# Last two cross-attention steps reordered around batch 0, and registers read once a loop step

## The chip, the cores and the metric

The kernel runs on one core of a Trainium2 chip. It is one launch; its time is the device time of that core in microseconds (us), the median of several executions. A core has TensorE (matmul, with its weight loads shown apart as PEld), VectorE (DVE), ScalarE (ACT), GpSimd (POOL) and SyncE (SP, which here only issues DMAs). Each engine runs its own queue in order; queues meet through semaphores alone.

## The reference

A decoder layer on x of 4 batches x 128 tokens x 512: cross-attention to 2048 context rows a batch (16 heads of 32), self-attention whose intermediate values are clamped into 0..1, and an expert-choice feed-forward block with 8 experts. Cut to what the change touches:

```
x = x + xattn(layernorm(x), ctx_1024, fside, mask)       # cross attention, softmax over unmasked keys
#   q = t @ Wq.T + bq;  k, v = split(mem @ Wkv.T + bkv)
#   out = softmax(q.k * scale + bias + pad) @ v @ Wout.T + bout
x = x + attn(layernorm(x), Wq, bq, Wk, bk, Wv, bv, Wo, bo)
#   v = clamp(h @ Wv.T + bv);  clamp on q, k, scores, probabilities, outputs
x = x + ffn(layernorm(x), gate_w, w1, w2)
```

`mask` is True on the rows at a batch's end, and True means that a key takes part; the rest is skipped. Each batch has at most 16 chunks of 128 context rows, most of which hold no such key.

## The kernel before

**Numbers.** Products of float32 are made of three matmuls of rounded parts: high x high, low x high, high x low. So a tensor that is multiplied is first turned on TensorE, its high part copied out by ScalarE (`transposed` there, into `tr_hi`) and its low part made by VectorE (`transposed` there, into `tr_lo`).

**Cross-attention** goes over a list of the chunks that hold a key in use, made at the start on the chip: `table` holds for each step t the chunk's number and its batch, and the number of steps, `last`. Here there are 11 steps: chunk 0 by itself, a loop of four trips with an odd and an even chunk each, then `prev` and `last`, written out. Which batch a step belongs to is known only at run time, so VectorE reads it from `table` into a register (`chunk_b`, line 299) and uses it to address the running maximum, the running sums and the running output of that batch (`running`, line 1032).

In a step TensorE writes the scores of all 16 heads into the four banks of `ps`; VectorE takes the maximum in two halves (`maximum`), ScalarE the exponentials in four groups of four heads (`exponents`, each with its sum), TensorE turns each group back into `ps` (`turn_probs`), VectorE and ScalarE copy them out, TensorE multiplies by the values (`values`), ScalarE copies the result, TensorE turns it (`turn_values`, into `po[:, 1]`, bank 7), and VectorE adds it to the running output in the next step (`add_values`). Keys and values of the following chunks are projected by TensorE in between (`key_terms`, `v_project`).

**After the cross-attention of a batch** its output is normalised (`reciprocals`, `attended`), turned (`turn_batch(1, b)`), projected by the output weights (`cross_terms`, `cross_project`), added to x (`cross_sum`), its mean and variance taken (`statistics`), the inverse root made by GpSimd (`shifts`), x normalised by ScalarE (`normed_cross`), turned (`turn_batch(2, b)`) and projected to the self-attention's values (`values_project`), then queries and keys. All of that for batches 0 to 2 is woven by hand into the steps `prev` and `last`: the order of every engine is the order of the code, and the bank of each product is set in the tables `TURN_BANKS`, `V2_BANKS` and `CROSS_BANKS` (banks 0 to 3 are `ps`, 4 `pk`, 5 `pv`, 6 and 7 `po`).

The lines that matter most: on TensorE 1734 to 1785, on VectorE 1095 to 1220, on ScalarE 688 to 717, on GpSimd 415 to 421. After that come the self-attention, the gate and the eight experts, whose weights are streamed in.

Of the kernel before, what the change touches and what calls it, by code (L numbers as in the profile page):

```python
# [6 lines left out]
ALU = mybir.AluOpType  # L7
# [8 lines left out]
P = 128  # L16
# [23 lines left out]
def decoder_layer(nc, x, ctx_t, key_bias, key_mask, wq, wk, wv, bv, wo, bo, bias_cols,  # L40
                  sq, sk, sv, sbv, so, sbo, gate, w1, w2, out):
    with ExitStack() as ctx:
# [211 lines left out]
        TURN_BANKS = [[6, 7, 5, 3], [6, 5, 6, 7], [0, 5, 1, 2], [4] * 4, [7, 2, 3, 1]]  # L254
        V2_BANKS = [3, 0, 1, 4]
# [156 lines left out]
        def _(pool):  # L412
            g = nc.gpsimd

            def shifts(n):

                for b in range(B):
                    pool.wait_ge(var_ok, n * B + b + 1)
                    g.tensor_tensor(rstd[:, b:b + 1], rstd[:, b:b + 1], minus_half[:, b:b + 1], ALU.pow).then_inc(rstd_ok, 1)  # L419
                    pool.wait_ge(rstd_ok, n * B + b + 1)  # L420
                    g.tensor_tensor(shift[:, b:b + 1], aggr[:, b, 0:1], rstd[:, b:b + 1], ALU.mult).then_inc(shift_ok, 1)
# [150 lines left out]
        def _(act):  # L572
# [133 lines left out]
            normed_cross(0)  # L706
            turned_out(last + 1)
            transposed(2, 0)
# [183 lines left out]
        def _(dve):  # L892
# [9 lines left out]
            def statistics(b, negate=False):  # L902
                link(v.bn_stats(stats[:, b], x_s[:, b]))
                link(v.bn_aggr(aggr[:, b], stats[:, b]))
                if negate:
                    negated_mean(b)
                v.tensor_scalar(rstd[:, b:b + 1], aggr[:, b, 1:2], EPS_LN, None, ALU.add).then_inc(var_ok, 1)  # L907

            def negated_mean(b):

                link(v.tensor_scalar(aggr[:, b, 0:1], aggr[:, b, 0:1], -1.0, None, ALU.mult))

            def normed_batch(b, done):
                dve.wait_ge(rstd_ok, b + 1)
                v.tensor_scalar(norm[:, b], x_s[:, b], aggr[:, b, 0:1], rstd[:, b:b + 1],
                                ALU.add, ALU.mult).then_inc(done, 1)
# [24 lines left out]
            statistics(0, True)  # L941
            dve.wait_ge(in_x[1], 16)
            statistics(1, True)
# [4 lines left out]
            statistics(2, True)  # L948
            dve.wait_ge(in_x[3], 16)
            statistics(3, True)  # L950
# [24 lines left out]
            def v_evacuate(t, odd):  # L975

                dve.wait_ge(v_mm, t + 1)
                v.tensor_tensor(v_s[:, odd].rearrange("p (j g) d -> p j g d", j=STRIPS)[:, :, :, 0:DH],
# [86 lines left out]
            def add_values(t, n):  # L1065

                st = running(state, t)
# [4 lines left out]
            def add_sums(t):  # L1072

                row = running(total, t)
# [20 lines left out]
            def odd_chunk(t):  # L1095
                nm = running(neg_max, t)
# [6 lines left out]
                add_values(t - 1, t)  # L1103
# [4 lines left out]
                rescale(t, running(state, t))  # L1108
                add_sums(t)

            def even_chunk(t):
                nm = running(neg_max, t)
# [4 lines left out]
                add_values(t - 1, t)  # L1117
# [3 lines left out]
                rescale(t, running(state, t))  # L1121
                turned_probs(t, 2)
                add_sums(t)

            dve.wait_ge(in_bv, 16)
            nm = running(neg_max, 0)
            maximum(0, nm, 0)
            maximum(0, nm, 1)
            v_evacuate(0, 0)
# [7 lines left out]
            rescale(0, running(state, 0))  # L1137
            turned_probs(0, 2)
            add_sums(0)
# [15 lines left out]
            add_values(prev - 1, prev)  # L1155
# [6 lines left out]
            transposed(1, 1)  # L1162
            rescale(prev, running(state, prev))
            add_sums(prev)
# [5 lines left out]
            def cross_output(b):  # L1170
                cross_sum(b)
                dve.wait_ge(o_out, b + 1)
                statistics(b, True)


            nm = running(neg_max, last)
            maximum(last, nm, 0)
            maximum(last, nm, 1)
            moved_maxima(last, nm)
            add_values(prev, last)  # L1180
            dve.wait_ge(total_ok, last)
            dve.wait_ge(summed, last)
            reciprocals(2, 3)
            attended(2)
            dve.wait_ge(pv_mm, last)
            turned_probs(last, 0)
            dve.wait_ge(biased_ok, B)
            cross_sum(0)
            transposed(1, 2)
            dve.wait_ge(pt_mm, 4 * last + 3)  # L1190
            v.tensor_copy(big_b[:, 2 * KC:3 * KC].rearrange("p h k -> p (h k)"), ps[:, 2]).then_inc(pt_dve, 1)
            dve.wait_ge(o_out, 1)
            statistics(0, True)
            rescale(last, running(state, last))
            add_sums(last)
            cross_output(1)
            transposed(2, 0)
            add_values(last, last + 1)
            dve.wait_ge(total_ok, last + 1)
            dve.wait_ge(summed, last + 1)  # L1200
# [945 lines left out]
```

## Time and profile before

| | us |
|---|---|
| median of 3 runs | 449.63 (449.61 to 449.63) |
| the profiled execution, its own time | 449.42 |
| its span in the trace | 447.7 |
| PE busy | 431.1 (96%) |
| PEld busy | 353.4 (79%) |
| DVE busy | 366.5 (82%) |
| ACT busy | 309.9 (69%) |
| POOL busy | 107.3 (24%) |

Times in the trace are counted from the span's start. A row of the timeline has the start, the duration, the engine, the line and operation, the tile written and those read, and in brackets how long the engine sat idle before it and what ended that. Instructions of an engine can overlap a little, since an instruction's row ends with its last write. Register, branch and semaphore instructions of an engine's sequencer (DVEq for VectorE's) are not counted as busy; they show in the view by source line. The stages are: start to 45 us, the loop over chunks 45 to 128, `prev` 128 to 139, `last` with what is woven in 139 to 160, self-attention and gate to 242, experts to the end.

### The profile page before, as it was taken

To read this page: it belongs to the slowest core of one execution; us is meant where nothing else is said; L and a number is where in the kernel's file an instruction comes from. 1 tells how busy PE (TensorE), PEld (TensorE's weight loads), DVE (VectorE), ACT (ScalarE), POOL (GpSimd) and SP (SyncE) were. 2 spreads that over 40 slices of the span, in tenths; PEclk is the share of its full clock that TensorE was granted. 3 is DMA by queue.
4 is the path that set the end of the run, shared out by engine and by line. 5 is a ranking of instruction groups with operands and counts; after the bars stand their busy time and mean duration, and the time that the engine had idled before them with its cause. 6 is when DMAs were issued, how large, how long until landed. Compare 5 with 4: busy or idle time off the path is not lost.

```text
span 447.7 us, 9700 instructions
## 1 busy us (share of the span) xinstructions
PE 431.1 (96%) x3359; PEld 353.4 (79%) x3361; DVE 366.5 (82%) x514; ACT 309.9 (69%) x635; POOL 107.3 (24%) x135
## 2 busy tenths in 40 slices
PE   8999999999998889999989999999999999999995
PEld 3788889898976679877768787878788787878794
DVE  7878878788887876868888998998989898998872
ACT  4746686868676534667366878878877778787852
POOL 7172000000010119100142430505050321405002
PEclk9999999999999999999999999999999999999999
DMA  8990201010007520700000699999999999999002
GB/s 274 386 344 19 49 3 47 0 47 0 0 2 236 187 93 2 281 3 3 1 1 1 247 386 387 386 387 387 376 327 340 339 321 341 327 354 319 28 1 94
DMA packets 43104, 82.04 MB, mean 183 GB/s; under 512 B 2629, under 2 KB 3782, under 8 KB 43078
## 3 DMA queue, kind: packets, MB, share of 16 engines
q1 hardware_dynamic: 41814, 81.09, 51.5%
q10 hardware_dynamic: 1264, 0.59, 0.5%
q8 instruction: 17, 0.28, 0.3%
q14 instruction: 9, 0.07, 0.1%
HBM read 80.57 MB, written 1.10 MB: 182 GB/s over the span
## 4 chain that ended last, share of the span: by engine, by line
PE 87%; DVE 7%; ACT 2%; DMA 2%; issue 1%; DVEq 1%; SPq 1%; ACTq 0%
PE po L1989 19%; PE pk L1989 12%; PE pv L1989 10%; PE ps L1528 4%; PE ps L1612 4%; PE pv L1509 4%; PE pv L1493 3%; PE po L2015 3%; PE pk L1509 3%; PE pv L1528 3%; PE ps L1673 3%; PE pk L1493 3%; PE po L1625 2%; PE ps L1605 2%; PE po L1528 2%; DMA ctx_s<-in_ctx_t 2%
## 5 line engine op out<-in xcount | busy, mean ns | idle before, releaser
L1423 DVE TENSOR_TENSOR w_lo<-att_w,w_hi 128x2048 fp32r<-128x2048 f32 x60 | 138.0, 2309 | 21.3 <-ACT w_hi L834 21.3
L834 ACT CAST w_hi<-att_w 128x2048 fp32r<-128x2048 f32 x60 | 115.3, 1921 | 15.4 <-PE po L1989 15.4
L589 ACT ACTIVATE big_a<-ps,negm 128x128 f32<-128x128 f32 x176 | 62.3, 396 | 3.9 <-DVE negm L1044 3.8
L1989 PE MATMUL po<-w_hi,ht_hi 128*128 128x512 f32 (+1 forms) x128 | 50.0, 391 | 0.0
L1989 PE MATMUL po<-w_hi,ht_lo 128*128 128x512 f32 (+1 forms) x128 | 48.7, 380 | 0.0
L1989 PE MATMUL po<-w_lo,ht_hi 128*128 128x512 f32 (+1 forms) x128 | 48.6, 380 | 0.0
L589 ACT ACTIVATION_READ_ACCUMULATOR big_a<-ps,negm 128x1 f32 x176 | 41.4, 235 | 0.0
L1041 DVE TENSOR_REDUCE mc<-ps 128x8 f32<-128x1024 f32 x22 | 26.9, 1221 | 10.1 <-PE ps L1605 9.4
L557 POOL CAST back_now<-state 128x128 fp32r (+1 forms) x8 | 8.6, 1074 | 94.4 <-PE ps L2034 87.5
L1989 PEld LDWEIGHTS po<-w_hi,ht_lo 128*128 128x128 f32 x128 | 24.0, 188 | 5.0
L1989 PEld LDWEIGHTS po<-w_lo,ht_hi 128*128 128x128 f32 x128 | 24.1, 188 | 4.4
L1989 PEld LDWEIGHTS po<-w_hi,ht_hi 128*128 128x128 f32 x128 | 24.0, 188 | 4.5
L1612 PE MATMUL ps<-ident,big_a 128*128 128x128 f32 x176 | 25.6, 274 | 0.9 <-ACT big_a L589 0.9
L1989 PE MATMUL pk<-w_hi,xin_hi 128*128 128x512 f32 x64 | 26.2, 409 | 0.0
L1989 PE MATMUL pv<-w_hi,xin_hi 128*128 128x512 f32 x64 | 25.9, 405 | 0.0
L551 POOL COPY x_now<-qk 128x512 f32 x7 | 16.3, 2323 | 38.2 <-PE pv L1989 38.2
L1989 PE MATMUL pk<-w_hi,xin_lo 128*128 128x512 f32 x64 | 25.3, 395 | 0.0
L1989 PE MATMUL pk<-w_lo,xin_hi 128*128 128x512 f32 x64 | 25.2, 394 | 0.0
L1989 PE MATMUL pv<-w_lo,xin_hi 128*128 128x512 f32 x64 | 25.2, 394 | 0.0
L1989 PE MATMUL pv<-w_hi,xin_lo 128*128 128x512 f32 x64 | 25.2, 394 | 0.0
L479 POOL COPY q_now<-qk 128x512 f32 x10 | 6.2, 615 | 79.3 <-PE ps L1605 79.3
L419 POOL TENSOR_TENSOR rstd<-rstd,minus_half 128x1 f32<-128x1 f32 x12 | 6.6, 553 | 74.4 <-DVE rstd L907 70.9
(427 smaller groups left out, 1092.8 us busy)
## 6 DMA issues: line engine op xcount, KB each, us to landing
att_w<-in_w SPq DMA_DIRECT2D x64, 1024.0 KB, 7.7
ctx_s<-in_ctx_t SPq DMA_DIRECT2D x6, 256.0 KB, 3.2
att_w<-in_ctx_t SPq DMA_DIRECT2D x5, 256.0 KB, 2.7
x_s<-in_x SPq DMA_DIRECT2D x4, 256.0 KB, 3.6
att_w<-in_wk SPq DMA_DIRECT2D x1, 1024.0 KB, 7.6
att_w<-in_wq SPq DMA_DIRECT2D x1, 1024.0 KB, 9.9
att_w<-in_wv SPq DMA_DIRECT2D x1, 1024.0 KB, 12.2
att_w<-in_sv SPq DMA_DIRECT2D x1, 1024.0 KB, 14.9
```

Of the source, the lines that this page charges most:

```text
L551: g.tensor_copy(x_now[:], now).then_inc(x_now_ok, 1)
L589: ins = a.activation(big_a[:, h], ps[:, c, g * P:(g + 1) * P], ACT.Exp, bias=negm[:, h:h + 1], accum_out=sums[:, h:h + 1])
L834: a.copy(w_hi[:, i % SLOTS], att_w[:, i]).then_inc(hi_ok, 1)
L1041: v.tensor_reduce(mc[:, hs], ps[:, 2 * half:2 * half + 2].rearrange("p c (g k) -> p (c g) k", k=P), AX.X, ALU.max).then_inc(loop_dve, 1)
L1423: v.tensor_tensor(w_lo[:, i % SLOTS], att_w[:, i], w_hi[:, i % SLOTS], ALU.subtract).then_inc(lo_ok, 1)
L1493: ins = mm((pk, pv)[half][:, g * 2 * P:(g + 1) * 2 * P], w[:, k, at:at + P], c[:, k], start=n == 0 and g == 0 and k == 0, stop=n == 2 and ...
L1509: ins = mm((pv, pk)[odd][:], c[:, k], w[:, 1, k], start=k == 0 and i == 0, stop=k == KC - 1 and i == 2, skip_group_check=True)
L1528: ins = mm(dst, l, r, start=n == 0, stop=n == len(pairs) - 1, skip_group_check=True)
L1612: ins = nc.tensor.transpose(ps[:, c, g * P:(g + 1) * P], big_a[:, c * KC + g], ident[:])
L1673: ins = mm(banks[g], w[:, 2, k, g * P:(g + 1) * P], t[:, k], start=first and k == 0, stop=end and k == KC - 1, skip_group_check=True)
L1989: ins = mm(dst, l, r, start=start and i == 0, stop=i == len(terms) - 1, skip_group_check=True)
L2015: ins = nc.tensor.transpose(po[:, 1, c * P:(c + 1) * P], h_s[:, q % 2, c * P:(c + 1) * P], ident[:])
```

## The change

**Registers.** `running` no longer reads the batch itself. Each loop trip reads three batch numbers at its top (of the step before, the odd and the even step) in place of one read at each use; the steps `prev` and `last` have theirs read right after the loop; chunk 0 needs none, as its batch is 0.

**Order.** On VectorE batch 0's cross output is added to x (`cross_sum(0)`) and batch 1's low part made (`transposed(1, 1)`) before the last chunk's maximum, batch 0's statistics stand between the two halves of that maximum, and batch 0's turned x (`transposed(2, 0)`) and its values (`values_out(0)`) come inside the last softmax. ScalarE normalises batch 0 between the second and the third group of exponentials. TensorE turns batch 0 and makes its value product in two halves around the last `turn_probs`, and puts three quarters of batch 2's cross product behind the turn of the last values. The value product of batch 0 goes to bank 7, so that `turn_values` waits until VectorE has taken it out; the running chunks' values move to slots 2 and 3 of `v_s`, since slot 0 is now filled earlier. In chunk 0 the value evacuation moves between the halves of the maximum.

**Small operations.** `reciprocals` has three operations instead of four. `statistics` gives the variance first and negates the mean without waiting; both count on `var_ok`, and its readers wait for the counts.

```diff
-        TURN_BANKS = [[6, 7, 5, 3], [6, 5, 6, 7], [0, 5, 1, 2], [4] * 4, [7, 2, 3, 1]]
-        V2_BANKS = [3, 0, 1, 4]
+        TURN_BANKS = [[6, 7, 5, 3], [6, 5, 6, 7], [4, 5, 1, 2], [4] * 4, [7, 2, 3, 1]]
+        V2_BANKS = [7, 0, 1, 4]
...
             exponents(prev, 3)
+            turned_last(prev)
             transposed(1, 1)
-            turned_last(prev)
             turned_out(last)
             exponents(last, 0)
             exponents(last, 1)
+            normed_cross(0)
             rescaling(last)
             exponents(last, 2)
+            transposed(2, 0)
+            exponents(last, 3)
             transposed(1, 2)
-            exponents(last, 3)
             turned_second(last)
             turned_last(last)
-            normed_cross(0)
             turned_out(last + 1)
-            transposed(2, 0)
...
+            def variance_and_mean(b):
+
                 v.tensor_scalar(rstd[:, b:b + 1], aggr[:, b, 1:2], EPS_LN, None, ALU.add).then_inc(var_ok, 1)
-
-            def negated_mean(b):
-
-                link(v.tensor_scalar(aggr[:, b, 0:1], aggr[:, b, 0:1], -1.0, None, ALU.mult))
+                v.tensor_scalar(aggr[:, b, 0:1], aggr[:, b, 0:1], -1.0, None, ALU.mult).then_inc(var_ok, 1)
...
-            def running(tensor, t):
-
-                b = chunk_b(dve, t)
+            def running(tensor, b):
+
                 return tensor[:, bass.ds(b, 1)].rearrange("p a n -> p (a n)")
...
-                link(v.tensor_scalar(norm_c[:, now], neg_max[:, now], 0.1 * MASKED, None, ALU.is_lt))
-                link(v.tensor_tensor(total[:, now], norm_c[:, now], total[:, now], ALU.mult))
+                link(v.scalar_tensor_tensor(total[:, now], neg_max[:, now], 0.1 * MASKED, total[:, now], ALU.is_lt, ALU.mult))
                 link(v.reciprocal(total[:, now], total[:, now]))
-                ins = v.tensor_tensor(norm_c[:, now], norm_c[:, now], total[:, now], ALU.mult)
+                ins = v.scalar_tensor_tensor(norm_c[:, now], neg_max[:, now], 0.1 * MASKED, total[:, now], ALU.is_lt, ALU.mult)
...
             maximum(0, nm, 0)
+            v_evacuate(0, 0)
             maximum(0, nm, 1)
-            v_evacuate(0, 0)
...
             with dve.Fori(1, prev, 2) as t:
-                odd_chunk(t)
-                even_chunk(t + 1)
-
+                before, odd_b, even_b = chunk_b(dve, t - 1), chunk_b(dve, t), chunk_b(dve, t + 1)
+                odd_chunk(t, odd_b, before)
+                even_chunk(t + 1, even_b, odd_b)
+
+            before, prev_b, last_b = chunk_b(dve, prev - 1), chunk_b(dve, prev), chunk_b(dve, last)
             dve.wait_ge(total_ok, prev)
             reciprocals(0, 1)
-            nm = running(neg_max, prev)
+            nm = running(neg_max, prev_b)
             maximum(prev, nm, 0)
...
+            dve.wait_ge(biased_ok, B)
+            cross_sum(0)
+            transposed(1, 1)
+            nm = running(neg_max, last_b)
+            maximum(last, nm, 0)
+            dve.wait_ge(o_out, 1)
+            statistics(0)
+            maximum(last, nm, 1)
+            moved_maxima(last, nm)
+            add_values(running(state, prev_b), last)
+            dve.wait_ge(total_ok, last)
+            dve.wait_ge(summed, last)
+            reciprocals(2, 3)
+            attended(2)
+            cross_sum(1)
+            dve.wait_ge(pv_mm, last)
+            turned_probs(last, 0)
+            transposed(2, 0)
+            dve.wait_ge(pt_mm, 4 * last + 3)
+            v.tensor_copy(big_b[:, 2 * KC:3 * KC].rearrange("p h k -> p (h k)"), ps[:, 2]).then_inc(pt_dve, 1)
+            rescale(last, running(state, last_b))
+            transposed(1, 2)
+            dve.wait_ge(o_out, 2)
+            statistics(1)
+            add_sums(last, running(total, last_b))
             dve.wait_ge(in_sb, 32)
             values_out(0)
+            add_values(running(state, last_b), last + 1)
+            dve.wait_ge(total_ok, last + 1)
+            dve.wait_ge(summed, last + 1)
+            reciprocals(3, 4)
+            attended(3)
+            transposed(2, 1)
...
             turn_values(last)
-            cross_terms(1, (1, 2))
+            cross_terms(1, (1, 2, 3))
             turn_probs(last, 0)
             turn_probs(last, 1)
-            cross_terms(1, (3,))
+            pe.wait_ge(o_out, 1)
+            turn_batch(2, 0)
             turn_batch(1, 2)
             turn_probs(last, 2)
+            pe.wait_ge(tr_lo_ok[2], 1)
+            pe.wait_ge(summed, last)
+            values_terms(0, (0, 1))
+            turn_probs(last, 3)
+            values_terms(0, (2, 3))
             pe.wait_ge(tr_lo_ok[1], 3)
-            pe.wait_ge(o_out, 1)
-            cross_terms(2, (0, 1))
-            turn_probs(last, 3)
-            cross_terms(2, (2, 3))
             values(last, 0, at_end=True)
-            turn_batch(2, 0)
+            cross_terms(2, (0,))
+            pe.wait_ge(v2_out, 1)
             turn_values(last + 1)
-            values_project(0)
+            cross_terms(2, (1, 2, 3))
             turn_batch(2, 1)
```

`values_terms(b, ks)` is new on TensorE: the same twelve matmuls as `values_project(b)`, those of the quarters `ks` alone, with the last one counting on `v2_mm`.

VectorE's queue at the top of the loop, before (`TENSOR_LOAD table` is the read of a register, `ISA` and `REGISTER_ALU` are its address, its bounds and the branch's counting, `mc` the maxima):

```order
L1142 UNCONDITIONAL_BRANCH
L1142 ISA
L300 TENSOR_LOAD table
L300 ISA x2
L1039 REGISTER_ALU
L1041 TENSOR_REDUCE mc<-ps 128x8
```

and after:

```order
L1139 UNCONDITIONAL_BRANCH
L1139 ISA
L300 TENSOR_LOAD table
L300 ISA x3
L300 TENSOR_LOAD table
L300 ISA x3
L300 TENSOR_LOAD table
L300 ISA x2
L1039 REGISTER_ALU
L1041 TENSOR_REDUCE mc<-ps 128x8
```

Two more reads stand between the branch and the odd chunk's first maximum.

TensorE's queue in the last softmax from its second turn of probabilities on, before (`norm` to `po` is batch 2's attention output turned, `tr_hi` with L1719 the cross product):

```order
L1612 MATMUL ps<-ident,big_a 128x128 x4
L1719 MATMUL pv<-w_hi,tr_hi 128x512
L1719 MATMUL pv<-w_lo,tr_hi 128x512
L1719 MATMUL pv<-w_hi,tr_lo 128x512
L1521 MATMUL po<-ident,norm 128x128 x4
L1610 REGISTER_ALU
L1612 MATMUL ps<-ident,big_a 128x128 x4
L1719 MATMUL pk<-w_hi,tr_hi 128x512
```

and after (`norm` to `pk` is batch 0's normalised x turned, L1734 its value product):

```order
L1612 MATMUL ps<-ident,big_a 128x128 x4
L1521 MATMUL pk<-ident,norm 128x128 x4
L1521 MATMUL po<-ident,norm 128x128 x4
L1610 REGISTER_ALU
L1612 MATMUL ps<-ident,big_a 128x128 x4
L1734 MATMUL po<-w_hi,tr_hi 128x512
```

The last quarter of batch 1's cross product left this place, batch 0's turn came in ahead of batch 2's, and batch 0's value product stands where batch 2's cross product stood.

VectorE's queue at the last chunk's maxima, before:

```order
L1041 TENSOR_REDUCE mc<-ps 128x8
L1043 REGISTER_ALU
L1044 ISA
L1044 SCALAR_TENSOR_TENSOR negm<-mc,neg_max 128x8
L1048 ISA
L1049 TENSOR_TENSOR mdiff<-negm,neg_max 128x16
```

and after, from the first half on (`stats` to `aggr` are batch 0's statistics):

```order
L1044 SCALAR_TENSOR_TENSOR negm<-mc,neg_max 128x8
L904 BN_STATS stats<-x_s 128x6
L905 BN_AGGR aggr<-stats 128x2
L910 TENSOR_SCALAR rstd<-aggr 128x1
L911 TENSOR_SCALAR aggr<-aggr 128x1
L1041 TENSOR_REDUCE mc<-ps 128x8
```

Four operations on batch 0 came in between the two halves.

## Rows read from the trace of the kernel before

**Rows 1.** View by stretches: start and end, length, then PE's busy time.

```profile
45.00:127.90 82.90, 82.58 (x993) 72.67 (x992) 66.68 (x133) 63.28 (x294) 5.35 (x9) 1.00 0.08 20
139.30:160.00 20.70, 16.32 (x115) 12.03 (x112) 17.24 (x42) 13.15 (x44) 2.74 (x6) 1.00 0.57 204
```

**Rows 2.** Timeline, VectorE, from trip 3's end to trip 4's first maximum.

```profile
103.77 0.69 DVE L1063 COPY big_b<-ps 128x512 f32<-128x512 f32 x1 [0.27 <-PE ps L1612]
...
104.50 0.18 DVE L1075 TENSOR_TENSOR total<-total,alpha 128x16 f32 x1
...
106.29 1.23 DVE L1041 TENSOR_REDUCE mc<-ps 128x8 f32<-128x1024 f32 x1 [1.33 <-PE ps L1605]
```

**Rows 3.** Timeline, ScalarE and TensorE, trip 4's odd chunk: exponentials and turns.

```profile
107.86 0.37 ACT L589 ACTIVATE big_a<-ps,negm 128x128 f32<-128x128 f32 x1
...
113.14 0.44 ACT L589 ACTIVATE big_a<-ps,negm 128x128 f32<-128x128 f32 x1
...
113.26 1.12 PE L1612 MATMUL ps<-ident,big_a 128*128 128x128 f32 x8
```

**Rows 4.** View of line 300, VectorE's sequencer, at trips 4 and 2.

```profile
L300 DVEq TENSOR_LOAD <-table x1: 315/315/315, 105.4 to 105.4; - x1
...
L300 DVEq SEQ_ASSERT  x1: 23/23/23, 106.0 to 106.0; - x1
...
L300 DVEq SEQ_ASSERT  x1: 23/23/23, 64.7 to 64.7; - x1
```

**Rows 5.** Timeline, VectorE, first maxima of trips 2 and 3.

```profile
64.83 1.23 DVE L1041 TENSOR_REDUCE mc<-ps 128x8 f32<-128x1024 f32 x1 [1.49 <-PE ps L1605]
...
85.56 1.23 DVE L1041 TENSOR_REDUCE mc<-ps 128x8 f32<-128x1024 f32 x1 [1.32 <-PE ps L1605]
```

**Rows 6.** Timeline, maxima of `prev` and `last`, and what stands ahead.

```profile
126.55 0.17 DVE L1086 TENSOR_TENSOR norm_c<-norm_c,total 128x16 f32<-128x16 f32 x1
127.37 1.23 DVE L1041 TENSOR_REDUCE mc<-ps 128x8 f32<-128x1024 f32 x1 [0.65 <-PE ps L1605]
...
137.24 1.07 PE L1605 MATMUL ps<-att_w,q_now 32*128 32x128 f32 x32
...
139.10 1.23 DVE L1041 TENSOR_REDUCE mc<-ps 128x8 f32<-128x1024 f32 x1 [0.64 <-issue]
```

**Rows 7.** Views of lines 308 and 300: two reads in a row.

```profile
L308 DVEq TENSOR_LOAD <-table x1: 310/310/310, 28.9 to 28.9; - x1
...
L300 DVEq TENSOR_LOAD <-table x1: 302/302/302, 29.5 to 29.5; - x1
```

**Rows 8.** Timeline, TensorE: a group behind a turn, in chunk 0 and later.

```profile
34.38 0.60 PE L1612 MATMUL ps<-ident,big_a 128*128 128x128 f32 x4
35.43 1.19 PE L1493 MATMUL pv<-w_hi,wk_hi 128*128 128x256 f32 x8 [0.45 <-DVE v_s L978]
...
149.17 0.60 PE L1612 MATMUL ps<-ident,big_a 128*128 128x128 f32 x4
149.53 0.48 PE L1719 MATMUL pk<-w_hi,tr_hi 128*128 128x512 f32 x1
```

**Rows 9.** Timeline, TensorE, in the last softmax and behind it.

```profile
145.61 0.66 PE L1521 MATMUL po<-ident,norm 128*128 128x128 f32 x4 [0.62 <-DVE norm L1093]
...
151.09 1.08 PE L1625 MATMUL po<-big_b,v_s 128*32 128x128 f32 x32
...
152.88 0.66 PE L1633 MATMUL po<-ident,att_w 128*128 128x128 f32 x4
...
159.24 0.50 PE L1528 MATMUL ps<-w_hi,tr_hi 128*128 128x512 f32 x1 [1.15 <-DVE tr_lo L921]
```

**Rows 10.** Timeline, batch 0's statistics and normalisation.

```profile
148.13 0.69 DVE L903 BATCH_NORM_STATS2 stats<-x_s 128x6 f32<-128x512 f32 x1
148.85 0.18 DVE L904 BATCH_NORM_AGGREGATE aggr<-stats 128x2 f32<-128x6 f32 x1
149.06 0.15 DVE L911 TENSOR_SCALAR aggr<-aggr 128x1 f32<-128x1 f32 x1
...
150.85 0.82 ACT L624 ACTIVATE norm<-x_s,shift,rstd 128x512 f32<-128x512 f32 x1 [0.46 <-POOL shift L421]
```

More of the change, by code:

```diff
@@ L947, in _ @@
             dve.wait_ge(in_x[2], 16)
-            statistics(2, True)
+            statistics(2)
             dve.wait_ge(in_x[3], 16)
-            statistics(3, True)
+            statistics(3)
             dve.wait_ge(place_mm, 1)
@@ L1070, in add_values, with add_sums @@
                 v.tensor_tensor(st, st, po[:, 1], ALU.add).then_inc(summed, 1)
-            def add_sums(t):
-                row = running(total, t)
+            def add_sums(t, row):
                 v.tensor_tensor(row, row, alpha[:], ALU.mult).then_inc(loop_dve, 1)
@@ L1093, in attended, with odd_chunk @@
                 v.tensor_tensor(natural(norm[:, b]), natural(state[:, b]), by_head(norm_c[:, b]), ALU.mult).then_inc(normed[1], 1)
-            def odd_chunk(t):
-                nm = running(neg_max, t)
+            def odd_chunk(t, b, before):
+                nm = running(neg_max, b)
                 maximum(t, nm, 0)
@@ L1102, in odd_chunk @@
                 split_pair(t + 2)
-                add_values(t - 1, t)
+                add_values(running(state, before), t)
                 v_evacuate(t + 1, 0)
@@ L1107, in odd_chunk, with even_chunk @@
                 turned_probs(t, 2)
[L1108 to L1112, printed above, removed]
+                rescale(t, running(state, b))
+                add_sums(t, running(total, b))
+            def even_chunk(t, b, before):
+                nm = running(neg_max, b)
                 maximum(t, nm, 0)
@@ L1116, in even_chunk @@
                 moved_maxima(t, nm)
-                add_values(t - 1, t)
+                add_values(running(state, before), t)
                 pair_keys(t + 1, 1)
@@ L1154, in _ @@
             transposed(1, 0)
-            add_values(prev - 1, prev)
+            add_values(running(state, before), prev)
             dve.wait_ge(summed, prev)
@@ L1161, in _ @@
             turned_probs(prev, 2)
-            transposed(1, 1)
-            rescale(prev, running(state, prev))
-            add_sums(prev)
+            rescale(prev, running(state, prev_b))
+            add_sums(prev, running(total, prev_b))
             def cross_sum(b):
@@ L1172, in cross_output @@
                 dve.wait_ge(o_out, b + 1)
[L1173 to L1200, printed above, removed]
-            reciprocals(3, 4)
-            attended(3)
-            cross_output(2)
-            transposed(2, 1)
-            transposed(1, 3)
-            split_att(3)
-            cross_output(3)
-            transposed(2, 2)
+                statistics(b)
             def values_out(b):
@@ L1214, in values_out @@
                 v.tensor_scalar(dst, dst, LO, HI, ALU.max, ALU.min).then_inc(v2_out, 1)
+            dve.wait_ge(biased_ok, B)
[4 more added lines that the diff above has]
+            dve.wait_ge(o_out, 1)
+            statistics(0)
+            maximum(last, nm, 1)
[14 more added lines that the diff above has]
+            dve.wait_ge(o_out, 2)
+            statistics(1)
+            add_sums(last, running(total, last_b))
             dve.wait_ge(in_sb, 32)
             values_out(0)
+            add_values(running(state, last_b), last + 1)
[4 more added lines that the diff above has]
+            transposed(2, 1)
+            cross_sum(2)
+            transposed(1, 3)
+            dve.wait_ge(o_out, 3)
+            statistics(2)
+            split_att(3)
+            cross_output(3)
+            transposed(2, 2)
             values_out(1)
@@ L1354, in _ @@
             dve.wait_ge(gate_sum_ok, 1)
+            dve.wait_ge(var_ok, 6 * B)
             for b in range(B - 1):
@@ L1727, in cross_project, with values_terms @@
                 project(2, b, banks[CROSS_BANKS[b]], o_mm)
+            def values_terms(b, ks):
+                now = slice(b * T, (b + 1) * T)
+                for k in ks:
+                    for i, (t, w) in enumerate(((tr_hi, w_hi), (tr_hi, w_lo), (tr_lo, w_hi))):
+                        ins = mm(banks[V2_BANKS[b]], t[:, k, now], w[:, 3, k], start=k == 0 and i == 0,
+                                 stop=k == KC - 1 and i == 2, skip_group_check=True)
+                if KC - 1 in ks:
+                    ins.then_inc(v2_mm, 1)
             def values_project(b):
```

36 lines of the change are left out of this document (16 added, 20 removed).

## The prediction

> **What bounds the kernel now.** The view by stretches comes first: in the loop over chunks TensorE is busy 82.58 of 82.90 us, and in the last softmax 16.32 of 20.70 [rows 1]. So 4.38 us are open to the reordering of the last two steps, and nearly nothing in the loop. But a busy TensorE is not one with time to spare, so the next view is the timeline of the loop's turn, followed from one chunk's scores to the next. In an odd chunk the chain is closed: VectorE's first maximum starts at 106.29, released by the scores [rows 2]; the first exponential follows at 107.86, the sixteenth starts at 113.14, and TensorE turns the last probabilities right after it, inside a group of eight from 113.26 that takes 1.12 [rows 3]. The reader is to see that scores, maximum, sixteen exponentials and turn leave no slack: whatever delays the first maximum of an odd chunk delays TensorE by the same. The third view is VectorE's own sequencer, whose register work is not counted as busy. Ahead of that maximum stand the loop's branch and one read of a register, whose last step starts at 106.0 in trip 4 and at 64.7 in trip 2 [rows 4]. In trip 2 the maximum starts at 64.83 [rows 5], so it can follow 0.13 after that step. At the loop's turn the read is therefore already within 0.00 (trip 2) to 0.16 us (trip 4) of deciding.
>
> **Registers read once a step.** Before, each read stands just ahead of its use. After, three stand together at the top of the loop, ahead of the odd chunk's first maximum, and serve both chunks. What one costs: an operation behind a read starts 0.82 after the one ahead of it (126.55 to 127.37), and a second place shows the same idle time, put down to issue, in front of the maximum at 139.10 [rows 6]; of the 0.82 about 0.10 is the spacing that two operations have anyway, so 0.72. Two reads in a row at the start of the kernel have their loads at 28.9 and 29.5, some 0.6 apart [rows 7]; there the address is fixed, in the loop a step works it out first. Bounds 0.64 to 0.82, taken 0.72.
> The reads that go from the loop were hidden, but for the one between the last copy of probabilities and the sums: 103.77 to 104.50 is 0.73 [rows 2], where the copy's 0.69 lets the next start after about 0.60, so the sums come 0.14 earlier. Two reads are added where none is hidden: 2 x 0.72 = 1.44. So the maximum can start 0.13 - 0.14 + 1.44 = 1.43 after the old read's last step: at 66.13 against 64.83 in trip 2 and at 107.43 against 106.29 in trip 4. Trip 2 loses 1.30, trips 3 and 4, which start 20.73 apart [rows 2, 5], 1.14 each: in all 3.6. What hid the first read is the scores' time on TensorE, and that cover is used up. With 0.64 the loss is 3.1, with 0.82 it is 4.2. In an even chunk VectorE waits for the scores anyway, and nothing is gained. The Trainium skill (Runtime: NRT & Kernel Launch, Instruction fetch mechanics) puts a register load, there from HBM, at about 200 ns; by that the two would cost 0.4 and the three trips together 0.5. The loads 0.6 apart speak against it [rows 7].
>
> **The start.** The value evacuation of chunk 0 moves ahead of the second maximum. TensorE's group at 35.43 waited for it; behind a turn the next group can start 0.36 later (149.17 to 149.53), here 34.74, so TensorE gains 0.70 [rows 8]. Then chunk 1's first maximum meets the three reads, and ScalarE's copy of the values stands ahead of its exponentials; both leave about 0.37. Bounds 0 and 0.70, taken 0.37, as the maximum is again what ends last.
>
> **Chunk prev.** Its maximum waits for three reads, which now stand ahead of the reciprocals, in place of one, less one small operation (0.21 apart, as 148.85 to 149.06 [rows 10]) and the 0.14: 1.44 - 0.35 = +1.09. Its sixteenth exponential moves as much; about 0.15 of that was spare, and the scores of the last chunk come 0.9 later. Against that, the last chunk's maximum stood 0.7 behind the scores' end (137.24 + 1.07, maximum at 139.10 [rows 6]) because of a read, and that read is gone: it starts at 139.3. The two nearly cancel. Adding batch 0 up and batch 1's low part now stand ahead of this maximum, and are done by 139.2.
>
> **The last softmax**, walked from 139.3. The first eight exponentials run 140.9 to 143.6. Between the two maxima VectorE now has batch 0's statistics (0.72 to the aggregate, then small ones [rows 10], about 1.2 in all): the second maximum, and with it batch 2's normalisation, comes later, and TensorE turns batch 2 at 146.0 (before 145.61 [rows 9]). GpSimd's power and shift lie under the first eight exponentials. ScalarE's normalisation, 0.82 [rows 10], starts at 143.6 and moves the other eight exponentials to 144.4 to 147.7. VectorE adds batch 1 up, copies probabilities and takes batch 0's low part at 147.1 to 147.8: until then TensorE waits some 1.2. From 147.9 it has work without a hole: half of batch 0's value product, the last turn, the other half, so that the last chunk's values start at 151.3 (before 151.09 [rows 9]). Three of batch 2's matmuls cover ScalarE's copy. The new wait for the value bank, which the turn of the values overwrites, ends at 152.8, ahead of that turn at 153.1 (before 152.88 [rows 9]); queued behind the wait are that turn and all that follows on TensorE. Nine matmuls and the turn of batch 1 reach 156.0; batch 3's turn follows its normalisation at 156.1 (three operations instead of four save 0.21 there), and batch 1's low part, which goes over ScalarE and VectorE, is there at 157.8. Then batch 1's value product starts, at 159.24 before [rows 9] and with the same work done: a gain of 1.45. Twelve matmuls of batch 0 were put into the old waits; about half of that comes back as the waits at 146.7 and 156.5. Bounds 0.9 (three hand-overs 0.2 later each) and 2.2 (both waits 0.4 shorter). What follows to the end is TensorE's own chain and moves with it.
>
> **Edits at nothing.** The mean negated without a wait, the two counts a batch that GpSimd waits on, slots 2 and 3 for the values and the other banks lie under TensorE's work; without that cover each statistics would give 0.2. GpSimd's added wait holds only its shift.
>
> **Sum**, against the profiled execution's 449.42, which stands 0.21 under the median 449.63: -0.37 + 3.6 - 1.45 = +1.8, so 451.2 for a profiled run and **451.4** for the median.
>
> **Rivals.** (1) The reads cost the maximum nothing, because the sequencer runs ahead while VectorE waits for the scores. For it: in trip 4 the scores still come 0.16 after the read. Against it: a read starts only once the operation before it has been let go, as the 0.82 shows [rows 6]. It decides if the maximum at the loop's turn still starts within 0.1 of the scores' end. Then the start keeps 0.7, the loop loses nothing, and the last maximum comes 0.9 earlier: -0.7 - 1.45 - 0.9 = -3.1, 446.5, faster. By the 200 ns of the Trainium skill (Runtime: NRT & Kernel Launch, Instruction fetch mechanics) it would be about 447.4. (2) The last softmax gives twice as much: the two waits that stay (1.2 and 1.3) come from a walk whose hand-overs are good to 0.2 each. At 2.9 the time is 449.63 - 0.37 + 3.6 - 2.9 = 450.0, no change. (3) It gives nothing: if VectorE brings batch 0's values out 1.7 later than 152.8, TensorE waits there one for one, as only 0.3 is spare: 449.63 - 0.37 + 3.6 = 452.9.
>
> **How the numbers follow.** A measurement tells about 0.2% (0.9 us) from no change. Forecast 0.68, its own range 450.6 to 452.3; rival 1 0.09, rival 2 0.13, rival 3 0.10. Faster 0.09, same 0.13, slower 0.78. The range 449.6 to 452.7 takes in the forecast with the bounds of the reads (0.5 less, 0.6 more), rival 2 and part of rival 3, and leaves rival 1 out.
>
> **What would show it.** After the change the odd chunk's first maximum should start about 1.2 behind the scores' end in trips 2 to 4, with issue ahead of it; a trip should take 21.9 instead of 20.73; and TensorE should show waits for exponentials there. The last chunk's maximum should start 10.9 after chunk prev's, not 11.7, and batch 1's value product 18.5 after that maximum, not 20.1. If the trips still take 20.7, the price of the reads is wrong and the kernel is faster; if they do take 21.9 and the last softmax gives over 2.5, it is a draw.

## The result and the profile after

| | before | after |
|---|---|---|
| median of 10 runs each, us | 449.62 | 450.72 |
| ratio, with its 95% interval | | 1.0026 (1.0018 to 1.0034) |
| the profiled execution: its time, its span, us | 449.42, 447.7 | 450.63, 448.9 |

The kernel is 1.1 us slower. In the profiled executions the difference is 1.2, of which 0.1 is there before chunk 0's scores; the rest is found in the rows below.

**The loop.** The view by stretches of the kernel after, with the columns of [rows 1], over the same two stretches of the program:

```profile
44.42:131.04 86.62, 84.19 (x996) 73.35 (x996) 65.71 (x132) 63.89 (x295) 4.61 (x8) 1.00 0.07 19
142.01:160.86 18.85, 16.54 (x139) 12.62 (x132) 15.20 (x37) 12.53 (x44) 1.50 (x4) 1.00 0.61 223
```

TensorE's idle time in the loop was 82.90 - 82.58 = 0.32 in [rows 1] and is now 86.62 - 84.19 = 2.43. In the last softmax it was 20.70 - 16.32 = 4.38 and is now 2.31. The first stretch ends at the same operation of VectorE, by which TensorE has now got some 0.9 further in its work, so idle time alone is no measure of the loss; the maxima are the better clock. The chain that ended last, over the loop's stretch, by line, first of before and then of after:

```profile
by line: PE ps L1612 17.4%; PE pv L1493 14.8%; PE pv L1509 14.4%; PE pk L1493 13.8%; PE pk L1509 13.4%; PE po L1625 9.7%; PE ps L1605 8.6%; PE po L1633 4.2%; PE ps L1600 3.5%; issue 0.4%
```

```profile
by line: ACT big_a L590 25.7%; PE pv L1493 14.1%; PE pk L1509 9.6%; PE ps L1612 9.2%; DVEq L300 7.7%; DVE mc L1041 7.1%; issue 7.0%; PE po L1625 4.7%; PE pk L1493 4.4%; PE ps L1605 4.1%; PE po L1633 2.0%; PE ps L1600 1.5%; DVE negm L1044 0.
```

Before, the chain through the loop is TensorE alone. After, it goes through ScalarE's exponentials, VectorE's maximum and, with 7.7%, the register reads of line 300. The timeline of VectorE shows where it starts; of after, as in [rows 2, 5]:

```profile
65.37 1.23 DVE L1041 TENSOR_REDUCE mc<-ps 128x8 f32<-128x1024 f32 x1 [2.40 <-PE ps L1605]
...
86.95 1.23 DVE L1041 TENSOR_REDUCE mc<-ps 128x8 f32<-128x1024 f32 x1 [2.35 <-PE ps L1605]
...
105.13 0.69 DVE L1063 COPY big_b<-ps 128x512 f32<-128x512 f32 x1 [0.53 <-PE ps L1612]
...
108.53 1.23 DVE L1041 TENSOR_REDUCE mc<-ps 128x8 f32<-128x1024 f32 x1 [2.35 <-PE ps L1605]
```

The first maxima of trips 2 to 4 are 21.58 apart (before 20.73), and each starts 0.95 to 1.00 behind the end of its scores, where the prediction has about 1.2. What stands in front of the maximum at 86.95 is shown by the chain in order of time (start, length, what; the three loads and the maximum):

```profile
84.83 0.31 DVEq L300
...
85.54 0.30 DVEq L300
...
86.25 0.30 DVEq L300
...
86.95 1.24 DVE mc L1041
```

Three loads, 0.71 apart, and the maximum 0.70 behind the last. And TensorE now waits for an exponential in front of the odd chunk's last turn, where [rows 3] have no wait; in trip 3:

```profile
94.37 0.66 PE L1612 MATMUL ps<-ident,big_a 128*128 128x128 f32 x4 [0.63 <-ACT big_a L590]
```

**Chunk prev.** Three reads stand in front of the reciprocals, the maximum follows at 130.51; the negation behind it takes 0.51 where it takes 0.17 elsewhere:

```profile
129.92 0.18 DVE L1081 SCALAR_TENSOR_TENSOR total<-neg_max,total 128x16 f32<-128x16 f32 x1 [2.14 <-issue]
...
130.51 1.23 DVE L1041 TENSOR_REDUCE mc<-ps 128x8 f32<-128x1024 f32 x1
131.88 0.51 DVE L1044 SCALAR_TENSOR_TENSOR negm<-mc,neg_max 128x8 f32<-128x8 f32 x1
132.31 1.21 DVE L1041 TENSOR_REDUCE mc<-ps 128x8 f32<-128x1024 f32 x1
```

Beside it, GpSimd normalises batch 0's output and copies queries:

```profile
130.74 1.08 POOL L492 TENSOR_TENSOR norm<-state,norm_c 128x512 f32<-128x512 f32 x1 [11.13 <-DVE norm_c L1083]
131.76 0.61 POOL L480 COPY q_now<-qk 128x512 f32 x1
```

**The last softmax.** TensorE, of after: its waits, the turn of the last values at 155.54, which doesn't wait, batch 1's value product at 160.10 (159.24 in [rows 9]) and the turn of batch 2's normalised x:

```profile
135.62 0.47 PE L1719 MATMUL pk<-w_hi,tr_hi 128*128 128x512 f32 x1 [0.98 <-DVE tr_lo L922]
...
148.44 0.66 PE L1521 MATMUL po<-ident,norm 128*128 128x128 f32 x4 [0.68 <-DVE norm L1090]
...
150.23 0.50 PE L1734 MATMUL po<-w_hi,tr_hi 128*128 128x512 f32 x1 [0.70 <-DVE tr_lo L922]
...
155.54 0.63 PE L1633 MATMUL po<-ident,att_w 128*128 128x128 f32 x4
...
160.10 0.51 PE L1528 MATMUL ps<-w_hi,tr_hi 128*128 128x512 f32 x1 [0.89 <-DVE tr_lo L922]
...
166.08 0.66 PE L1521 MATMUL ps<-ident,norm 128*128 128x128 f32 x4
```

The last chunk's maximum is at 141.81 (139.10 in [rows 6]). The turn at 166.08 is 0.51 behind the start of the matmul ahead of it (165.57) where 0.23 is the spacing: a hole of 0.28 that before did not have. What made it late is on GpSimd, whose power took 2.59 beside a weight split on VectorE:

```profile
162.32 2.59 POOL L419 TENSOR_TENSOR rstd<-rstd,minus_half 128x1 f32<-128x1 f32 x1 [8.44 <-DVE aggr L911]
164.99 0.19 POOL L422 TENSOR_TENSOR shift<-aggr,rstd 128x1 f32<-128x1 f32 x1
```

```profile
162.22 2.28 DVE L928 TENSOR_TENSOR w_lo<-att_w,w_hi 128x2048 fp32r<-128x2048 f32 x1
```

From one maximum to the next the 1.1 us add up like this (after less before, in us; the predicted ones are those of the prediction's walk):

| stretch | predicted | measured |
|---|---|---|
| chunk 0's scores to trip 1's first maximum | -0.37 | -0.33 |
| trip 2, trip 3, trip 4 | +1.30, +1.14, +1.14 | +0.77, +0.85, +0.85 |
| to chunk prev's first maximum | +1.09 | +0.90 |
| from there to the last chunk's | -0.89 | -0.43 |
| to batch 1's value product | -1.65 | -1.85 |
| from there to the end | 0 | +0.34 |
| sum | +1.8 | +1.1 |

### The profile page after: what moved, and what is told of

Read it like the earlier page. It is cut to its first block, busy times and chain, and to the rows that moved or that the text cites. A ratio compares the mean times of both kernels' runs of the same rounds, so it can differ in the third digit from the quotient of the medians.

```text
span 448.9 us, 9619 instructions
## 1 busy us (share of the span) xinstructions
PE 431.3 (96%) x3361; PEld 353.6 (79%) x3361; DVE 362.9 (81%) x510; ACT 309.4 (69%) x635; POOL 108.5 (24%) x135
## 4 chain that ended last, share of the span: by engine, by line
PE 74%; DVE 11%; ACT 7%; issue 3%; DVEq 2%; DMA 2%; POOL 1%; SPq 0%; ACTq 0%
PE po L2002 19%; PE pk L2002 12%; PE pv L2002 10%; ACT big_a L590 5%; PE po L2028 3%; PE ps L1528 3%; PE pv L1493 3%; DVE mc L1041 3%; PE pv L1528 3%; PE ps L1673 3%; PE ps L1612 2%; PE po L1528 2%; DVEq L300 2%; PE pk L1509 2%; DMA ctx_s<-in_ctx_t 2%
## 5 line engine op out<-in xcount | busy, mean ns | idle before, releaser
L419 POOL TENSOR_TENSOR rstd<-rstd,minus_half 128x1 f32<-128x1 f32 x12 | 8.7, 725 | 70.5 <-DVE aggr L911 70.5
L1612 PEld LDWEIGHTS ps<-ident,big_a 128*128 128x128 f32 x176 | 20.7, 140 | 5.8 <-ACT big_a L590 3.4
```

The costliest lines, as they stand in the source:

```text
L1612: ins = nc.tensor.transpose(ps[:, c, g * P:(g + 1) * P], big_a[:, c * KC + g], ident[:])
```

## The experiments

Theory 1 is the prediction's: reads that stand ahead of an odd chunk's first maximum are the loss, the rest of the change is a gain. Its rival, theory 2: the loss lies in something else that the change did to the loop, its turn or the values' new slots. Two smaller questions came from the trace: whether GpSimd and VectorE hold each other up, and what freed the start. The ratios are against the kernel before on the same chip, whose median there was 449.66 beside the first four runs and 449.43 beside the others.

**1. Each read back at its use**, in the loop, in chunk 0 and in the last two steps.

```diff
-            def running(tensor, b):
+            def running(tensor, t):
+                b = chunk_b(dve, t)
...
-                before, odd_b, even_b = chunk_b(dve, t - 1), chunk_b(dve, t), chunk_b(dve, t + 1)
-                odd_chunk(t, odd_b, before)
-                even_chunk(t + 1, even_b, odd_b)
+                odd_chunk(t, t, t - 1)
+                even_chunk(t + 1, t + 1, t)
...
-            before, prev_b, last_b = chunk_b(dve, prev - 1), chunk_b(dve, prev), chunk_b(dve, last)
+            before, prev_b, last_b = prev - 1, prev, last
```

> The changed kernel with each batch number read again ahead of its use, in the loop and in the last two steps; all else as changed. Theory 1 (the reads that stand ahead of the odd chunk's first maximum are the loss): trips go back from 21.58 to 20.73, three times 0.85 = 2.55; trip 1 gives back 0.36 of the start's gain, chunk prev 0.90; the reads that return in the last softmax cost 0 to 0.7. So 446.9 to 447.6 against 450.7, and 2.0 to 2.7 under the kernel before. Theory 2 (the loss is in the loop's turn itself or in the values' new slots, not in the count of reads ahead of the maximum): trips stay at 21.58 and the time within 0.5 of 450.7.

447.16, ratio 0.9943 (0.9926 to 0.9959). The first maxima of trips 3 and 4 and of `prev` on VectorE:

```profile
84.91 1.23 DVE L1042 TENSOR_REDUCE mc<-ps 128x8 f32<-128x1024 f32 x1 [1.32 <-PE ps L1605]
...
105.63 1.23 DVE L1042 TENSOR_REDUCE mc<-ps 128x8 f32<-128x1024 f32 x1 [1.33 <-PE ps L1605]
...
126.37 1.23 DVE L1042 TENSOR_REDUCE mc<-ps 128x8 f32<-128x1024 f32 x1 [0.65 <-PE ps L1605]
```

Trips take 20.72 again, and `prev`'s maximum is 20.74 behind trip 4's instead of 21.98. The values' slots and the whole new order of the last two steps are still in, so theory 2 falls for them. It also measures the reordering alone: from the last chunk's maximum to the end it takes 307.85 us, against 308.60 before and 307.09 after. The reads that are back in this stretch cost 0.76, a little over the expected 0.7.

**2. The registers alone, on the kernel before.** The loop's and the last steps' reads as in the change, and chunk 0 without reads; the order of the work stays that of before.

```diff
             with dve.Fori(1, prev, 2) as t:
-                odd_chunk(t)
-                even_chunk(t + 1)
+                before, odd_b, even_b = chunk_b(dve, t - 1), chunk_b(dve, t), chunk_b(dve, t + 1)
+                odd_chunk(t, odd_b, before)
+                even_chunk(t + 1, even_b, odd_b)
 
+            before, prev_b, last_b = chunk_b(dve, prev - 1), chunk_b(dve, prev), chunk_b(dve, last)
```

> The kernel before with the registers' part of the change alone: three reads at the top of a trip, three behind the loop, none in chunk 0. Theory 1: trips 21.58, +2.55; trip 1 +0.4 to 0.9; chunk prev +0.9; the read in front of the last chunk's maximum and one in the last softmax go, -0.7 to -1.3. So 452.0 to 453.3 against 449.6. Theory 2: if the loss is in the slots or in the reordering, 448.3 to 449.6.

451.83, ratio 1.0043 (1.0027 to 1.0059), a little under the expected range. Its maxima of trips 3 and 4:

```profile
86.59 1.22 DVE L1040 TENSOR_REDUCE mc<-ps 128x8 f32<-128x1024 f32 x1 [2.34 <-PE ps L1604]
...
108.18 1.23 DVE L1040 TENSOR_REDUCE mc<-ps 128x8 f32<-128x1024 f32 x1 [2.35 <-PE ps L1604]
```

21.59 apart: the whole loss of the loop comes with the registers. From the last chunk's maximum to the end it takes 307.69, 0.91 less than before, though the order there is the old one: reads stood on the path in the last softmax as well. The range was missed at the start, where 0.4 to 0.9 of loss was expected: trip 1's maximum comes 0.5 earlier than before, since TensorE's wait there is gone without the move of the evacuation (run 8).

**3. The loop's three reads apart.**

```diff
-                before, odd_b, even_b = chunk_b(dve, t - 1), chunk_b(dve, t), chunk_b(dve, t + 1)
-                odd_chunk(t, odd_b, before)
-                even_chunk(t + 1, even_b, odd_b)
+                odd_b = chunk_b(dve, t)
+                odd_chunk(t, odd_b)
+                even_chunk(t + 1, chunk_b(dve, t + 1), odd_b)
...
                 split_pair(t + 2)
+                before = chunk_b(dve, t - 1)
                 add_values(running(state, before), t)
```

> The changed kernel with the loop's three reads apart: the odd chunk's ahead of its maximum, that of the step before ahead of adding the values, the even chunk's ahead of its own maximum. The last two steps as changed. Theory 1: trips 20.6 to 20.75, 2.55 back and 0.36 in trip 1: 447.8. Theory 2: 450.7, as the number of reads per trip is the same three.

447.63, ratio 0.9946 (0.9931 to 0.9960). Trips take 20.72:

```profile
85.10 1.23 DVE L1041 TENSOR_REDUCE mc<-ps 128x8 f32<-128x1024 f32 x1 [1.47 <-PE ps L1606]
...
105.82 1.23 DVE L1041 TENSOR_REDUCE mc<-ps 128x8 f32<-128x1024 f32 x1 [1.47 <-PE ps L1606]
```

The number of reads in a trip is the same three; only their place differs, and the 2.5 us are back. With the same number of reads, the place decides.

**4. Two more reads at the top.**

```diff
                 before, odd_b, even_b = chunk_b(dve, t - 1), chunk_b(dve, t), chunk_b(dve, t + 1)
+                again, more = chunk_b(dve, t - 1), chunk_b(dve, t)
```

> The changed kernel with two more reads, unused, at the top of a trip. Theory 1, with every read at 0.66 to 0.70 and nothing left to hide it: trips 22.9 to 23.0, four trips 5.3 to 5.6 longer, 456.0 to 456.3. By a price of 0.2 a read 452.3. Theory 2: within 0.5 of 450.7.

455.81, ratio 1.0134 (1.0119 to 1.0148). The maxima of trips 3 and 4:

```profile
91.34 1.23 DVE L1041 TENSOR_REDUCE mc<-ps 128x8 f32<-128x1024 f32 x1 [3.58 <-issue]
...
114.17 1.23 DVE L1041 TENSOR_REDUCE mc<-ps 128x8 f32<-128x1024 f32 x1 [3.59 <-issue]
```

A trip takes 22.83, 1.25 more for two reads: 0.62 each, under the expected 0.66 to 0.70. In VectorE's sequencer a trip's five loads stand with seven steps of address and bounds, the three of the kernel after with five: the added reads show no address step of their own. So the price is of the reads themselves, and it adds up one for one.

**5. VectorE's weight split held until GpSimd's shift.**

```diff
             statistics(2)
+            dve.wait_ge(shift_ok, 7)
             split_att(3)
```

> The changed kernel, with VectorE's third weight split (2.28 us, two operands) held until GpSimd has made batch 2's shift. Theory A (GpSimd's power took 2.59 instead of 0.55 because VectorE's split ran beside it): the power takes 0.55, ScalarE's normalisation of batch 2 starts 2.0 earlier, TensorE's turn of it follows the matmuls without the hole of 0.28 in front of 166.08, and the split is still done before the sum at 166.0: 0.28 to 0.35 less, 450.4. Theory B (the 2.59 is the power's own): it stays, the split then ends near 167.5, batch 3's sum comes 1.5 later and the time is up to 1.5 longer.

449.91, ratio to before 1.0011 (1.0000 to 1.0022). GpSimd's power and VectorE's split:

```profile
161.72 0.55 POOL L419 TENSOR_TENSOR rstd<-rstd,minus_half 128x1 f32<-128x1 f32 x1 [8.44 <-DVE aggr L911]
```

```profile
162.57 2.29 DVE L928 TENSOR_TENSOR w_lo<-att_w,w_hi 128x2048 fp32r<-128x2048 f32 x1 [0.87 <-POOL shift L422]
```

The power takes 0.55, and from the last chunk's maximum to the end it is 306.78 instead of 307.09. So the 2.59 was not the power's own: theory A. Of the 0.8 by which the median is under that of the kernel after, this accounts for 0.31; in the profiled execution the rest lies ahead of chunk 0's scores (28.35 for 28.90).

**6. The reads of the last steps behind the reciprocals.**

```diff
-            before, prev_b, last_b = chunk_b(dve, prev - 1), chunk_b(dve, prev), chunk_b(dve, last)
             dve.wait_ge(total_ok, prev)
             reciprocals(0, 1)
+            before, prev_b, last_b = chunk_b(dve, prev - 1), chunk_b(dve, prev), chunk_b(dve, last)
```

> The changed kernel with the three reads after the loop placed behind the reciprocals instead of ahead of them. Theory A (the negation behind chunk prev's first maximum took 0.51 instead of 0.17 because GpSimd's normalisation product of 1.08 ran beside it): the first maximum stays within 0.1 of 130.51, the product is over before the negation, which takes 0.17; second maximum 0.34 earlier, 450.4. Theory B (the 0.51 comes from the reads or from the maximum): 0.51 stays and the time too. Either way the reads keep their full price, as nothing else lies in front of the maximum.

450.48, ratio to before 1.0016 (1.0005 to 1.0027). GpSimd's product and VectorE's maximum and negation:

```profile
129.03 1.08 POOL L492 TENSOR_TENSOR norm<-state,norm_c 128x512 f32<-128x512 f32 x1 [9.03 <-DVE norm_c L1083]
```

```profile
130.94 1.22 DVE L1041 TENSOR_REDUCE mc<-ps 128x8 f32<-128x1024 f32 x1 [2.06 <-issue]
132.30 0.17 DVE L1044 SCALAR_TENSOR_TENSOR negm<-mc,neg_max 128x8 f32<-128x8 f32 x1
132.39 1.22 DVE L1041 TENSOR_REDUCE mc<-ps 128x8 f32<-128x1024 f32 x1
```

GpSimd's product and the copy behind it are over by 130.65, and the negation takes 0.17; the last chunk's maximum comes 10.95 behind `prev`'s instead of 11.30. The first maximum itself is no earlier (22.02 behind trip 4's, after 21.98), as both theories said. The median agrees with that, but its interval overlaps that of the kernel after: 0.3 us is less than the medians can tell apart, and the rows carry the verdict.

**7. All reads where they are hidden.** The loop as in run 3, the last steps' three reads in chunk 0, and the split held as in run 5.

```diff
             pair_keys(1, 0)
+            prev_b = chunk_b(dve, prev)
             part_split(2, 0, 1)
             turned_probs(0, 0)
             part_split(2, 1, 2)
+            last_b = chunk_b(dve, last)
             pair_keys(1, 1)
+            before_b = chunk_b(dve, prev - 1)
             turned_probs(0, 1)
...
-            before, prev_b, last_b = chunk_b(dve, prev - 1), chunk_b(dve, prev), chunk_b(dve, last)
```

> The changed kernel with the loop's reads apart as in the third run, the three reads of the last two steps made once in chunk 0, between long operations, and the third weight split held. If the reads ahead of the two maxima are the loss and the rest of the change is a gain: trips 20.72, chunk prev's maximum 20.4 to 20.8 behind trip 4's instead of 21.98, the last one 10.9 to 11.0 behind that instead of 11.30, no hole before batch 2's turn. From the third run's 447.6: 1.2 + 0.34 + 0.28 less, 445.8; if the reads in chunk 0 aren't hidden, up to 0.7 more, 446.5.

445.79, ratio 0.9917 (0.9898 to 0.9936): faster than both kernels. The first maxima of trip 4, `prev` and `last`:

```profile
105.20 1.23 DVE L1041 TENSOR_REDUCE mc<-ps 128x8 f32<-128x1024 f32 x1 [1.47 <-PE ps L1609]
...
125.93 1.23 DVE L1041 TENSOR_REDUCE mc<-ps 128x8 f32<-128x1024 f32 x1 [0.76 <-PE ps L1609]
...
137.15 1.22 DVE L1041 TENSOR_REDUCE mc<-ps 128x8 f32<-128x1024 f32 x1
```

`prev`'s maximum is 20.73 behind trip 4's, and the hole before batch 2's turn is gone. One expected number missed: the last maximum is 11.22 behind `prev`'s, not 10.9 to 11.0. TensorE has no hole there any more (scores of `prev` at 124.79, of `last` at 136.01): 11.22 is its own work, and it is the bound again.

**8. The evacuation's move alone, on the kernel before.**

```diff
             maximum(0, nm, 0)
+            v_evacuate(0, 0)
             maximum(0, nm, 1)
-            v_evacuate(0, 0)
```

> The kernel before with the value evacuation of chunk 0 moved between the two maxima and nothing else. As the prediction has it: TensorE's group at 35.43 starts 0.6 to 0.7 earlier, trip 1's first maximum 13.1 to 13.4 behind chunk 0's instead of 13.78: 0.4 to 0.7 less, 449.1. If it was the reads' going that freed the start: the maximum stays at 13.7 to 13.8, time 449.6.

448.37, ratio 0.9983 (0.9968 to 0.9998), less than the expected 449.1. TensorE's turn and the next group, as in [rows 8], first of this run and then of run 2, which has no move:

```profile
33.83 0.60 PE L1612 MATMUL ps<-ident,big_a 128*128 128x128 f32 x4
34.18 1.19 PE L1493 MATMUL pv<-w_hi,wk_hi 128*128 128x256 f32 x8
```

```profile
34.32 0.60 PE L1611 MATMUL ps<-ident,big_a 128*128 128x128 f32 x4
34.67 1.20 PE L1492 MATMUL pv<-w_hi,wk_hi 128*128 128x256 f32 x8
```

In both the group follows 0.35 behind the turn, where it was 1.05 in [rows 8]: 0.70, as the prediction priced it. From chunk 0's scores to chunk 1's it is 13.09 or 13.10 in all kernels with either part, 13.78 before. From chunk 0's scores to the end this run takes 0.74 less than before; the medians differ by 1.06. The rest is most likely not of its making: in its profiled execution 0.56 lies ahead of these scores (28.24 for 28.80), a stretch that this edit does not touch and in which the ten traces differ by more (28.24 to 29.61). So the move does what the prediction says when it stands alone, but within the change it brought nothing that the going of chunk 0's reads had not brought by itself.

What held the evacuation in the kernel before, and not in run 2, is the negation ahead of it on VectorE, beside the third of GpSimd's four adds. First before, then run 2:

```profile
33.38 1.29 POOL L484 TENSOR_TENSOR x_s<-x_s,bo_b 128x512 f32<-128x512 f32 x1
...
33.48 1.21 DVE L1044 SCALAR_TENSOR_TENSOR negm<-mc,neg_max 128x8 f32<-128x8 f32 x1
```

```profile
33.30 0.17 DVE L1043 SCALAR_TENSOR_TENSOR negm<-mc,neg_max 128x8 f32<-128x8 f32 x1
...
33.31 1.32 POOL L484 TENSOR_TENSOR x_s<-x_s,bo_b 128x512 f32<-128x512 f32 x1
```

Before, the negation starts 0.10 behind the add and takes 1.21, and the evacuation follows at 34.61. In run 2 the register step ahead of the negation is gone; it starts 0.01 ahead of the add and takes 0.17, and the evacuation follows at 33.38. So run 2's gain at the start hangs on some 0.1 us between two engines. No run tries this alone; it is read from the rows.

## Why the prediction was right and where it was not

The forecast was 451.4 and the result is 450.72: slower, as forecast, with each large term of the right sign. That the total is off by only 0.7 is partly luck: the loop lost 1.1 less than forecast, while the way to the last maximum and the stretch behind the last softmax cost 0.46 and 0.34 more.

**The reads: mechanism right, term too large.** Runs 1 to 4 show from four sides that "three stand together at the top of the loop, ahead of the odd chunk's first maximum", and that the cover that hid the first one is used up. A read costs 0.71 here (taken 0.72, bounds 0.64 to 0.82), and the two reads that run 4 adds, which show no address step, 0.62 each. The Trainium skill (Runtime: NRT & Kernel Launch, Instruction fetch mechanics) puts a register load from HBM at some 200 ns. The reads of after, from a table made on the chip, stand 0.71 apart, and the 447.4 that followed from the 200 ns did not come. The term of the sum that failed is the loop's **+3.6**; it measured +2.47 (0.77, 0.85 and 0.85), below its own bounds of 3.1 to 4.2. The two added reads were priced right, 1.44 for 2 x 0.71 = 1.42. What was left out is the loop's branch. Its three steps on VectorE's sequencer, at the end of trip 2, before and after:

```profile
L1142 DVEq ALU_OP  x1: 40/40/40, 84.1 to 84.1; - x1
...
L1142 DVEq FUSED_REGOPS  x1: 74/74/74, 84.6 to 84.6; - x1
```

```profile
L1139 DVEq ALU_OP  x1: 40/40/40, 84.5 to 84.5; - x1
...
L1139 DVEq FUSED_REGOPS  x1: 74/74/74, 84.7 to 84.7; - x1
```

0.5 from the first step to the last before, 0.2 after; at the end of trip 1 it is 0.8 (63.2 to 64.0) and 0.3 (62.8 to 63.1). The differences, 0.3 and 0.5, are those by which trips 3 and 4 and trip 2 lost less than forecast; that the branch is the reason is read from these rows, and no run varied it alone. The shorter branch is in run 1 too (83.4 to 83.7), whose loop has every read of before; what makes it shorter was not tried and stays open.

**The start: -0.37, measured -0.33.** Right in size and in its two halves (0.70 gained by the group, about half lost to chunk 1's maximum). The cause was named too narrowly: run 2 has the gain without the move. What the prediction took for the evacuation's place alone was, in the kernel before, a negation of 1.21 beside GpSimd's adds (run 8).

**Chunk prev: the maximum right, the way to the last one not.** Forecast +1.09, measured +0.90. The step "it starts at 139.3. The two nearly cancel" failed: the last maximum came 0.47 later, beyond what the loop had lost, where 0.2 was forecast. The negation beside GpSimd's copy took 0.34 more (run 6), and all that VectorE does behind it came later. The prediction had no price for that: it took VectorE's small operations at their length elsewhere. The last chunk's scores, forecast 0.9 later, came 1.19 later, through TensorE's wait of 0.98 at 135.62 for batch 0's low part. Most of that wait comes with the late first maximum: run 6, with a negation of 0.17, still waits 0.79 there, and run 7, whose maximum is not late, does not wait.

**The last softmax: -1.65, measured -1.85, with the credit misplaced.** The walk holds up to batch 1's value product: waits of 0.68 and 0.70 for the predicted 1.2, of 0.89 for 1.3, and none for the value bank at the turn at 155.54. But the prediction gives this gain to the reordering. Runs 1 and 2 part it, counted from the last maximum to the end: the reordering with its fewer small operations 0.75, the reads alone 0.91 (before, idle time of 0.65 to 0.67 put down to issue stood in front of two of VectorE's operations there), both together 1.51. That reads had been on the path in the last softmax the prediction didn't say.

**"What follows to the end is TensorE's own chain and moves with it" failed**, by 0.34. Batch 2's statistics now end right as a weight split of 2.28 starts; GpSimd's power, which starts beside it, was held, and the turn of batch 2 came 0.28 late. Run 5 takes the hole away.

**The rivals.** Rival 1 (reads cost nothing) fell with the trips of 21.58. Rival 2 (the last softmax gives 2.9) did not come, nor did rival 3 (it gives nothing). What the prediction has as 1.45, from `prev` to batch 1's value product, measured 1.38, and 1.04 with the 0.34 lost behind it.

## What to carry to other kernels

In these runs a register read costs VectorE's queue some 0.6 to 0.7 us that do not show as busy time. Behind a long operation it was free (run 3); ahead of the operation whose wait ends last, and with its cover used up, it was paid in full (run 4). So fewer reads are no aim in themselves: put each behind something long, or outside the loop, and look at which wait ends last where the saved ones are gathered. When a small operation of VectorE moves, look at what GpSimd does at its new time, and the other way round.

## What the runs showed of the hardware

VectorE and GpSimd held each other up. GpSimd's power took 2.59 beside a split on VectorE that had started 0.10 ahead of it, and 0.55 without (run 5). A negation of 128 x 8 took 0.51 where GpSimd's copy had started 0.12 ahead of it, and 0.17 without (run 6); it ended at 132.39, the copy at 132.37. The expectation of run 6 named the product ahead of that copy; by the rows the product was over at 131.82, before the negation began. The maximum, which reads `ps`, kept its 1.23 beside the product.

The Trainium skill (SBUF — State Buffer, Who interferes with whom) says that a VectorE instruction with two inputs from SBUF and a GpSimd instruction that reads SBUF can't run together, and that the one issued later waits until the other is done. Both cases agree with that, one each way round, and so does chunk 0's negation in the kernel before, which took 1.21 where it started 0.10 behind one of GpSimd's adds.

The loop's branch took 0.2 to 0.8 us for the same three steps, by kernel and by trip. Nothing run here tells why.
